# Keys for counting like edges: spread over the partitions by TensorE into PSUM, instead of loaded from HBM

## The chip, the cores and the metric

One core of one Trainium2 chip runs the whole program as a single launch. The metric is the time of one execution on the device, in microseconds (us).

## The reference, cut to what matters

Four graph layers, each with a residual, run on 6250 nodes with 128 features. `edge_index` holds 106250 edges (50000 pairs in both directions and a loop at each node), sorted by destination.

```python
edge_index = jnp.stack([src, dst])
h = jnp.maximum(_layernorm(x), 0.0)
x = x + L0(h, edge_index)      # an MLP on each edge gives its weight; degrees; a weighted sum of rows
h = jnp.maximum(_layernorm(x), 0.0)
x = x + L1(h, edge_index)      # two graph convolutions; segment_sum(h[src] * norm, dst)
h = jnp.maximum(_layernorm(x), 0.0)
x = x + L2(h, src, dst)        # message MLP, segment_sum(m[senders], receivers), update MLP
h = jnp.maximum(_layernorm(x), 0.0)
x = x + L3(h, edge_index)      # three graph convolutions
```

Layer 0 needs a value for each edge. The six sums of layers 1 to 3 are all over the same edges without a weight of their own, so the kernel builds a dense matrix once, how many edges lead from node s to node d, and multiplies by it six times.

## The kernel before, in words

**Tiles.** Edges lie 128 to a tile, on the partitions. 880 tile steps make 220 groups of four (`S = 4`, `GROUPS = 220`). For the count matrix the same edges are taken in 104 runs of 1024 edges, 832 tiles (`COLS`).

**The gather stage.** For each group GpSimd (POOL) issues four indirect DMAs that gather 128 rows each from `table` into a ring of six groups (`gather`, L715, `RING = 6`). Before it gathers group g it waits for `e_pre` of group g - 6, which `add_halves` on VectorE sets (L1373), and for SP's store of that ring slot. The edge MLP runs as a pipeline with fixed lags, written out for each engine. In step a VectorE does `write_weights(a - 4)` (L1386 to L1400), `reduce_logits(a - 3)` (L1377, L1381), `add_halves(a - 2)` and `write_onehots(a)` (L1365). TensorE does in step a `sum_degrees(a - 4)` (L1025, waits for `e_weight`, set by L1400), `dst_half(a - 1)` (L1011, after it loads four window numbers into registers) and `turn_onehots(a)` (L1002). ScalarE copies and applies the activations in between. Each engine works through its list in order.

**Counting like edges.** Edges of a tile that have the same source and destination must become one entry of the matrix. Each edge gets a key; for each of the 832 tiles `compare` (L1337) on VectorE compares the tile's row of 128 keys, the same row on all partitions, with the tile's column of keys, multiplies by a mask of weights and sums along the row. Compares are put into the gaps of `write_weights`, up to four in a step (`compare_for(g + 4, 1)`), and after `write_onehots`; step a has to finish all tiles that belong to group a, 832 / 220 = 3.78 a group. After every 32 tiles `dedupe` turns the counts into entries and places.

The rows of keys come from HBM: the key tile is turned by TensorE (L995), copied to SBUF (L1321) and stored as `key_list` (SP, L593); then 104 loads (`load_keys`, L512) read 1024 keys each and write them to all 128 partitions, 512 KB, into a ring of three (`key_row`, which the profile names by the memory it shares, `spare_sum`). SP issues the loads three groups ahead, in the queue in which it also stores gathered rows and one-hots and zeroes the matrix in HBM. The mask of weights lies in PSUM (`ps_weight`, L1323), the keys in SBUF.

**The scatters.** `scatter` (L723) on POOL adds the entries to the matrix `adj` with 832 indirect DMAs. The first ones stand between the gathers, four behind every third group from the 123rd on; the rest follow the last gather.

**After that** VectorE, ScalarE and TensorE finish layer 0 beside POOL's scatters. The dense sums (L1091) take the matrix in six sets of windows, each of which waits until the scatters that it needs have landed; SP loads the pieces, ScalarE and VectorE widen them, TensorE multiplies.

Of the kernel before, what the change touches and what calls it, by code (L numbers as in the profile page):

```python
# [4 lines left out]
P = 128  # L5
# [12 lines left out]
TC = -(-T // P)  # L18
# [5 lines left out]
SUMS = 4  # L24
LOW = 3
KEPT = 4
KEYS = 3
NORMS = 4
GROUPS = -(-STEPS // S)
KPAD = TPAD  # L30
# [7 lines left out]
MC = -(-NW // MB)  # L38
# [7 lines left out]
DB = -(-N // P)  # L46
# [6 lines left out]
RUN = 1024  # L53
RUN_TILES = RUN // P
# [3 lines left out]
COLS = RUNS * RUN_TILES  # L58
# [54 lines left out]
for u in range(len(UNITS)):  # L113
    if block_of(u):
        e, message = END[u], UNITS[u][0] == 1
# [11 lines left out]
CROSS = 6  # L127
# [7 lines left out]
def after(eng, sem, value):  # L135

    if value > 0:
        eng.wait_ge(sem, value)


def pipeline(count, stages):

    for at in range(count + max(lag for lag, _ in stages)):
        for lag, stage in stages:
            if 0 <= at - lag < count:
                stage(at - lag)


def build(nc, a, out):
    f32, i32, bf16, f16, f32r = mybir.dt.float32, mybir.dt.int32, mybir.dt.bfloat16, mybir.dt.float16, mybir.dt.float32r  # L150
    ALU, ACT, AX = mybir.AluOpType, mybir.ActivationFunctionType, mybir.AxisListType
# [4 lines left out]
    onehot_list = nc.dram_tensor("onehot_list", (GROUPS, P, S * P), bf16, kind="Internal").ap()  # L156
    low_list = nc.dram_tensor("low_list", (KPAD, P), bf16, kind="Internal").ap()
    edge_list = [nc.dram_tensor(n, (TPAD, P), i32, kind="Internal").ap() for n in ("src_list", "dst_list")]
    key_list = nc.dram_tensor("key_list", (KPAD, P), f32, kind="Internal").ap()
    adj = nc.dram_tensor("adj", (BLOCKS * P << ROW_BITS, 1), f16, kind="Internal").ap()  # L160
    x_list = nc.dram_tensor("x_list", (NB * P, D), f32, kind="Internal").ap()
    adj_rows = adj.rearrange("(w p r) o -> w p (r o)", p=P, r=1 << ROW_BITS)
# [1 line left out]
    with ExitStack() as ctx, ExitStack() as early:  # L164
# [3 lines left out]
        def sem(name):  # L168
            return ctx.enter_context(nc.semaphore(name))
# [8 lines left out]
        ident = sb("ident", [P, P])  # L178
# [7 lines left out]
        room = spare_sum[:, :, :].rearrange("p c j -> p (c j)").bitcast(f32)  # L186
# [20 lines left out]
        corner = room[:, at:at + P]  # L207
        assert at + P <= DB * P // 2

        key_row = room[:, 0:KEYS * RUN].rearrange("p (r t e) -> p r t e", r=KEYS, t=RUN_TILES)  # L210
        assert KEYS * RUN <= DB * P // 2

        slots = sb("slots", [P, SLOT_RING, P], f32r)
        w_mlp_cat = sb("w_mlp_cat", [P, 2 * MH])
# [24 lines left out]
        key = sb("key", [P, KPAD], f32, early)  # L239
# [4 lines left out]
        same = [sb(f"same{k}", [P, CROSS - 1 + k, P], bf16, early) for k in range(2)]  # L244
# [7 lines left out]
        first_weight = sb("first_weight", [P, CROSS, P], bf16, early)  # L252
# [17 lines left out]
        with ExitStack() as first:  # L270
# [6 lines left out]
            place_n = sb("place_n", [P, KPAD], i32, first)  # L277
            changed = sb("changed", [P, KPAD], bf16, first)
            late = sb("late", [P, SLOTS], f32, first)
        dst_nat = weight  # L280
        key_rows = place_n[:, :].bitcast(f32).rearrange("p (c j) -> p c j", c=TC)


        with ExitStack() as turned:
# [50 lines left out]
        ps = ctx.enter_context(nc.psum_tensor("ps", [P, 4096], f32))  # L335
        BANK = 512
# [1 line left out]
        ps_onehot_t = ps[:, 0:2 * BANK].bitcast(bf16).rearrange("p (r n) -> p r n", r=2)[:, :, 0:S * P].rearrange(  # L338
            "p r (s e) -> p r s e", s=S)

        ps_weight = ps[:, 2 * BANK:2 * BANK + CROSS * P].rearrange("p (t e) -> p t e", t=CROSS)
        ps_mlp = ps[:, 4 * BANK:6 * BANK].rearrange("p (r s m) -> p r s m", r=2, m=MH)
        ps_deg = ps[:, 6 * BANK:6 * BANK + NW * (PARTS + 1)]
        ps_inv = ps[:, 4 * BANK:6 * BANK].rearrange("p (r n) -> p r n", r=2)[:, :, 0:S * DB].rearrange("p r (s c) -> p r s c", s=S)
# [6 lines left out]
        ps_edges = ps[:, 4 * BANK:4 * BANK + 2 * TC * P].rearrange("p (e k) -> p e k", e=2)  # L351
        ps_changes = ps[:, 4 * BANK:6 * BANK].rearrange("p (h k) -> p h k", h=2)[:, :, 0:KPAD // 2]
        ps_runs = ps_changes
        ps_keys = ps[:, 4 * BANK:4 * BANK + KPAD]
        ps_carry_b = ps[:, 6 * BANK:6 * BANK + SLOTS]
        ps_carry_p = ps[:, 7 * BANK:7 * BANK + 1]
        ps_sum = [ps[:, k * BANK:k * BANK + HALVES * D] for k in range(3)]
# [36 lines left out]
        first_parts = sem("first_parts")  # L394
        node_taken = sem("node_taken")
# [29 lines left out]
        changed_set = sem("changed_set")  # L425
        runs_counted = sem("runs_counted")
        keys_set = sem("keys_set")
        keys_turned = sem("keys_turned")
        key_rows_set = sem("key_rows_set")
        keys_stored = sem("keys_stored")  # L430
        key_row_in = [sem(f"key_row_in{j}") for j in range(KEYS)]
        deduped = sem("deduped")
        deduping = sem("deduping")
        compared = sem("compared")
# [68 lines left out]

        def counted(g):
            return range(COLS * g // GROUPS, COLS * (g + 1) // GROUPS)

        def runs_begun(g):
            return [t // RUN_TILES for t in counted(g) if t % RUN_TILES == 0]

        def load_keys(eng, n):  # L510
            after(eng, compared, RUN_TILES * (n - KEYS + 1))
            eng.dma_start(key_row[:, n % KEYS, :, :].rearrange("p t e -> p (t e)"),  # L512
                          key_list[n * RUN_TILES:(n + 1) * RUN_TILES, :].rearrange("t e -> (t e)").partition_broadcast(P)
                          ).then_inc(key_row_in[n % KEYS], 16)

        def windows(g, engine):

# [41 lines left out]
        def _(sp):  # L559
# [22 lines left out]
            for i in range(MC):  # L582
# [6 lines left out]
                if i == STEPS_READ:  # L589
                    sp.wait_ge(low_set, 1)  # L590
                    sp.dma_start(low_list.rearrange("(c p) j -> p c j", p=P), low_b[:, :, :]).then_inc(low_stored, 16)
            sp.wait_ge(key_rows_set, 1)
            sp.dma_start(key_list.rearrange("(c p) j -> p c j", p=P), key_rows[:, :, :]).then_inc(keys_stored, 16)  # L593


            sp.wait_ge(keys_stored, 16)
            for g in range(3):
                for n in runs_begun(g):
                    load_keys(sp, n)
            sp.wait_ge(zero_set, 2)  # L600
            for g in range(GROUPS):
                rows_gathered(sp, g)
                sp.dma_start(h_rows[g].rearrange("p (s d) -> p s d", s=S), rows_0[:, g % RING, :, MH:MH + D]).then_inc(rows_kept[g % RING], 16)
                sp.wait_ge(onehots, g + 1)
                sp.dma_start(onehot_list[g].rearrange("p (s e) -> p s e", s=S), onehot_b[:, g % HELD, :, :]).then_inc(onehot_kept[g % HELD], 16)
                for n in runs_begun(g + 3) if g + 3 < GROUPS else ():
                    load_keys(sp, n)
                w = g // 2
                if g % 2 == 0 and w < DB:
                    if w > 0:  # L610
                        sp.dma_start(adj_rows[w, :, 0:w * P], zero16[:, 0:w * P]).then_inc(zeroed, 16)
                    sp.dma_start(adj_rows[w, :, w * P:(w + 1) * P], ident16[:, :]).then_inc(zeroed, 16)
                    if w < DB - 1:
                        sp.dma_start(adj_rows[w, :, (w + 1) * P:DB * P], zero16[:, 0:(DB - 1 - w) * P]).then_inc(zeroed, 16)
                elif g % 2 == 0 and w < BLOCKS:
                    sp.dma_start(adj_rows[w, :, 0:DB * P], zero16[:, :]).then_inc(zeroed, 16)
                if g == 2:
                    sp.dma_start(adj_rows[0, :, DUMP * P:(DUMP + 1) * P], zero16[:, 0:P]).then_inc(zeroed, 16)
# [21 lines left out]
            for n, (u, c0, c1) in enumerate(PIECES):  # L640
                q, w, u0, u1, kind = UNITS[u]
# [280 lines left out]
        def _(pe):  # L922
# [7 lines left out]
            for k in range(TC):  # L930
                for c in range(TC):
                    last = nc.tensor.matmul(ps_tile_t[:, k:k + 1], reached[:, c, k * P:(k + 1) * P], ones_b[:, 0:1],
                                            start=(c == 0), stop=(c == TC - 1))
# [34 lines left out]
            for e in range(2):  # L968
                for c in range(TC):
                    last = nc.tensor.transpose(ps_edges[:, e, c * P:(c + 1) * P], rows_n[:, e, c, :], ident[:, :])  # L970
# [3 lines left out]
            for k in range(2):  # L974
                first, last = k * (KPAD // 2), (k + 1) * (KPAD // 2)
# [9 lines left out]
            for k in range(2):  # L985
# [5 lines left out]
                last = nc.tensor.matmul(ps_runs[:, k, :], ones_b, zero16[:, 0:KPAD // 2].bitcast(bf16), start=False, stop=True)  # L991
            last.then_inc(runs_counted, 1)
            pe.wait_ge(keys_set, 1)
            for c in range(TC):
                last = nc.tensor.transpose(ps_keys[:, c * P:(c + 1) * P], key[:, c * P:(c + 1) * P], ident[:, :])  # L995
            last.then_inc(keys_turned, 1)

            def turn_onehots(g):
                pe.wait_ge(onehots, g + 1)
# [48 lines left out]
            pe.wait_ge(zero_set, 2)  # L1048
            add_no_degrees(True)
            pe.wait_ge(degrees_set, 1)  # L1050
            pipeline(GROUPS, [(4, sum_degrees), (1, dst_half), (0, turn_onehots)])
            add_no_degrees(False)
            pe.wait_ge(inverses_split, 1)
            pipeline(GROUPS, [(0, spread_inverses), (2, sum_rows)])
# [107 lines left out]
        def _(dve):  # L1162
            made = [0]

            def link(instruction):

                made[0] += 1
                instruction.then_inc(prep, 1)
                dve.wait_ge(prep, made[0])
# [147 lines left out]
            dve.wait_ge(runs_counted, 1)  # L1317
            by_half = key[:, :].rearrange("p (h k) -> p h k", h=2)
            nc.vector.scalar_tensor_tensor(by_half, ps_runs, float(1 << ROW_BITS), by_half, ALU.mult, ALU.add).then_inc(keys_set, 1)
            dve.wait_ge(keys_turned, 1)  # L1320
            nc.vector.tensor_copy(key_rows[:, :, :].rearrange("p c j -> p (c j)"), ps_keys).then_inc(key_rows_set, 1)  # L1321

            link(nc.vector.tensor_copy(ps_weight, first_weight[:, :, :]))  # L1323

# [2 lines left out]
            def compare():  # L1329
                t = due[0]  # L1330
                due[0] += 1
                n, r = t // RUN_TILES, t % RUN_TILES
                batch, i = n // S, n % S
                if r == 0:
                    dve.wait_ge(key_row_in[n % KEYS], 16 * (n // KEYS + 1))
                after(dve, compared, t - 1)
                nc.vector.scalar_tensor_tensor(same[r % 2][:, 0:1, :], key_row[:, n % KEYS, r:r + 1, :], key[:, t:t + 1],  # L1337
                                               ps_weight[:, CROSS - 1:CROSS, :], ALU.is_equal, ALU.mult,
                                               accum_out=count[:, batch % 2, r * S + i:r * S + i + 1]).then_inc(compared, 1)

                if t % BATCH == BEHIND and t > BATCH:
                    dedupe(batch - 1)
# [335 lines left out]
```

## Time and profile before

| | |
|---|---|
| median of 3 runs | 4355.72 us (4355.33 to 4358.36) |
| the profiled execution | 4359.57 us, span of its instructions 4357.8 us |
| busy in the span | TensorE 72%, VectorE 58%, POOL 54%, ScalarE 49% |
| mean granted clock of TensorE | 0.812 of full speed |
| moved by DMA | 954.67 MB |

The span runs from the first to the last instruction; the rest of the profiled time lies around it. A granted clock of 0.50 is 1.2 GHz, of 1.00 is 2.4 GHz. In the rows, L715 is line 715 of the kernel; "issue" is time in which an engine waited for nothing that the profile shows; POOL's spans are rough.

### The profile page before, as it was taken

To read this page: it belongs to the slowest core of one execution; us is meant where nothing else is said; L and a number is where in the kernel's file an instruction comes from. 1 tells how busy PE (TensorE), PEld (TensorE's weight loads), DVE (VectorE), ACT (ScalarE), POOL (GpSimd) and SP (SyncE) were. 2 spreads that over 40 slices of the span, in tenths; PEclk is the share of its full clock that TensorE was granted. 3 is DMA by queue.
4 is the path that set the end of the run, shared out by engine and by line. 5 is a ranking of instruction groups with operands and counts; after the bars stand their busy time and mean duration, and the time that the engine had idled before them with its cause. 6 is when DMAs were issued, how large, how long until landed. Compare 5 with 4: busy or idle time off the path is not lost.

```text
span 4357.8 us, 88025 instructions
## 1 busy us (share of the span) xinstructions
PE 3133.0 (72%) x26717; PEld 2896.7 (66%) x26717; DVE 2514.7 (58%) x11482; ACT 2145.4 (49%) x3978; POOL 2353.6 (54%) x2044
## 2 busy tenths in 40 slices
PE   4555555333333466666997739967999999999999
PEld 3343434222222355565996739967999999999999
DVE  6766666444444799997222223487666555555444
ACT  1222222111111355555996739855555666666665
POOL 3777777777777888888888888522111000000111
PEclk7555555555555699998998869999999999999999
DMA  4999997555555799995996759734666778777887
GB/s 128 345 379 360 370 360 216 140 139 133 136 139 141 171 235 233 234 233 106 233 254 154 187 97 228 221 100 142 227 228 230 233 255 257 242 254 255 260 277 228
DMA packets 628725, 954.67 MB, mean 219 GB/s; under 512 B 192650, under 2 KB 451057, under 8 KB 623152
## 3 DMA queue, kind: packets, MB, share of 16 engines
q1 hardware_dynamic: 451824, 840.25, 59.6%
q0 software_dynamic: 171904, 107.02, 14.7%
q8 instruction: 234, 3.83, 0.3%
q10 hardware_dynamic: 4544, 1.77, 0.2%
q14 instruction: 219, 1.79, 0.1%
HBM read 754.44 MB, written 194.32 MB: 218 GB/s over the span
## 4 chain that ended last, share of the span: by engine, by line
POOL 40%; PE 34%; issue 14%; DMA 7%; DVE 5%; SPq 1%; ACT 0%; POOLq 0%; DVEq 0%; ACTq 0%
PE ps L1091 29%; POOL adj L723 24%; POOL rows L715 15%; DMA adj<-count,place 4%; DMA spare_sum<-key_list 1%; PE ps L1133 1%; DMA h_rows<-rows 1%; PE ps L1145 1%; PE ps L1142 1%; PE ps L1106 1%; DMA rows<-table,src_of 1%; DVE summed_f L1525 0%; DVE norm_d L1572 0%; DMA x<-in_x 0%; PE ps L1119 0%
## 5 line engine op out<-in xcount | busy, mean ns | idle before, releaser
L1091 PE MATMUL ps<-tab,wide 128*128 128x256 f32 x14945 | 1936.5, 287 | 152.2 <-DVE summed_f L1525 127.4
L1091 PEld LDWEIGHTS ps<-tab,wide 128*128 128x128 f32 x14945 | 1840.8, 192 | 158.5 <-DVE summed_f L1525 131.1
L901 ACT CAST wide<-pieces 128x896 fp32r<-128x896 f16 x1497 | 1344.0, 939 | 536.0 <-PE ps L1091 386.1
L723 POOL DMA_INDIRECT adj<-count,place x832 | 1314.9, 1580 | 258.3 <-issue 243.1
L715 POOL DMA_INDIRECT rows<-table,src_of x880 | 845.8, 961 | 317.9 <-issue 261.3
L1657 DVE CAST wide<-pieces 128x896 fp32r<-128x896 f16 x603 | 368.4, 623 | 250.1 <-PE ps L1091 249.2
L757 POOL DMA_DIRECT2D out<-x_rows x49 | 26.8, 546 | 887.9 <-DVE x_rows L1622 880.0
L1337 DVE SCALAR_TENSOR_TENSOR same<-spare_sum,key,ps 128x128 bf16<-128x128 f32 x832 | 281.8, 340 | 362.3 <-DMA spare_sum<-key_list 362.3
L1011 PE MATMUL ps<-dst_mlp,onehot_t 128*128 x2640 | 367.7, 232 | 154.9 <-DVE pre L1373 77.2
L1025 PE MATMUL ps<-weight_parts,onehot_b 128*128 128x4 bf16 x880 | 131.1, 185 | 420.4 <-DVE weight_parts L1400 405.2
L1011 PEld LDWEIGHTS ps<-dst_mlp,onehot_t 128*128 128x128 bf16 x2640 | 275.8, 104 | 236.9 <-issue 177.5
L1025 PEld LDWEIGHTS ps<-weight_parts,onehot_b 128*128 128x128 bf16 x880 | 92.0, 105 | 497.2 <-issue 476.2
L836 ACT ACTIVATE onehot<-plain,norm 128x128 f32<-128x128 bf16 x880 | 281.0, 390 | 226.9 <-DVE norm L1443 225.6
L1629 DVE TENSOR_SCALAR slots<-window_iota_b,deg 103x128 fp32r<-103x128 bf16 x294 | 86.1, 293 | 482.5 <-PE ps L1106 482.5
L803 ACT COPY onehot_t<-ps 128x512 bf16<-128x512 bf16 x220 | 128.9, 586 | 458.1 <-PE ps L1002 454.0
L755 POOL DMA_DIRECT2D x_list<-x_rows x98 | 53.4, 545 | 504.3 <-DVE norm_d L1517 319.1
L1043 PE MATMUL ps<-rows,onehot 128*128 128x128 f32 x1760 | 263.9, 295 | 1.8 <-ACT onehot L836 1.7
L813 ACT ACTIVATE tanh_half<-logit,half_b 128x4 f32<-128x4 f32 x220 | 65.5, 298 | 405.4 <-DVE logit L1381 404.3
L1002 PE MATMUL ps<-ident_b,onehot_b 128*128 128x128 bf16 x880 | 129.9, 302 | 158.5 <-DVE onehot_b L1365 158.5
L1034 PE MATMUL ps<-inv_parts,low_t 128*128 128x49 bf16 x2640 | 109.5, 188 | 172.6 <-DVE low_t L1429 172.2
L1043 PEld LDWEIGHTS ps<-rows,onehot 128*128 128x128 f32 x1760 | 226.1, 201 | 2.3 <-ACT onehot L836 2.1
L1034 PEld LDWEIGHTS ps<-inv_parts,low_t 128*128 128x128 bf16 x2640 | 86.1, 98 | 212.3 <-DVE low_t L1429 200.4
(256 smaller groups left out, 3905.4 us busy)
## 6 DMA issues: line engine op xcount, KB each, us to landing
pieces<-adj SPq DMA_DIRECT2D x527, 448.0 KB
pieces<-adj SPq DMA_DIRECT2D x297, 672.0 KB
h_rows<-rows SPq DMA_DIRECT2D x220, 256.0 KB
rows<-h_rows SPq DMA_DIRECT2D x220, 256.0 KB
spare_sum<-key_list SPq DMA_DIRECT2D x104, 512.0 KB
pieces<-adj SPq DMA_DIRECT2D x155, 224.0 KB
onehot_list<-onehot_b SPq DMA_DIRECT2D x220, 128.0 KB
low_row<-low_list SPq DMA_DIRECT2D x220, 128.0 KB
```

Of the source, the lines that this page charges most:

```text
L715: nc.gpsimd.indirect_dma_start(out=rows_0[:, g % RING, s, :], out_offset=None, in_=table[:, :], in_offset=bass.IndirectOffsetOnAxis(ap=src ...
L723: nc.gpsimd.indirect_dma_start(out=adj[:, :], out_offset=bass.IndirectOffsetOnAxis(ap=place[:, k:k + 1], axis=0), in_=count16[:, k:k + 1], ...
L836: last = nc.scalar.activation(onehot[:, g % SUMS, s, :], plain[:, g % KEPT, s, :], ACT.Copy, scale=norm[:, g % NORMS, s:s + 1])
L901: nc.scalar.copy(to, of).then_inc(cast_act, 1)
L1002: last = nc.tensor.transpose(ps_onehot_t[:, g % 2, s, :], onehot_b[:, g % HELD, s, :], ident_b[:, :])
L1011: last = nc.tensor.matmul(ps_mlp[:, g % 2, s, :], onehot_t[:, g % 2, s, :], dst_mlp[:, bass.ds(window[s], 1), part, :].rearrange("p o m -> ...
L1025: last = nc.tensor.matmul(ps_deg[:, bass.ds(window[s] * (PARTS + 1), PARTS + 1)], onehot_b[:, g % HELD, s, :], weight_parts[:, g % 2, s, : ...
L1034: last = nc.tensor.matmul(ps_inv[:, g % 2, s, :], low_t[:, g % 2, s, :], inv_parts[:, part, :], start=part == 0, stop=part == PARTS - 1)
L1043: last = nc.tensor.matmul(products[:, g % SUMS, s, :], onehot[:, g % SUMS, s, :], rows[:, g % RING, s, :], start=True, stop=True)
L1091: last = nc.tensor.matmul(ps_sum[u % 3], wide[:, t % SUB_RING, c - c0, :], tab[q % 2][:, c, :, :].rearrange("p t d -> p (t d)"), start=(c ...
L1337: nc.vector.scalar_tensor_tensor(same[r % 2][:, 0:1, :], key_row[:, n % KEYS, r:r + 1, :], key[:, t:t + 1], ps_weight[:, CROSS - 1:CROSS, ...
L1657: nc.vector.tensor_copy(to, of).then_inc(cast_dve, 1)
```

## The change

Rows of keys are no longer turned, stored and loaded. TensorE makes each row where it is needed: a transpose of the tile's column of keys, read with step 0 as if it were 128 equal columns, writes the row to all 128 partitions of PSUM. Four tiles make a batch in one PSUM bank (`KEY_BATCH`), three banks a ring (`KEY_RING`). `spread_keys` is the last stage of TensorE's pipeline step and makes the batches up to the end of the next step's group; the first batch is made ahead of the pipeline. `compare` waits for its batch, and reads the keys from PSUM and the mask from SBUF, the other way round than before.

```diff
@@ constants and tiles
-KEYS = 3
+KEY_BATCH = 4
+KEY_RING = 3
-    key_list = nc.dram_tensor("key_list", (KPAD, P), f32, kind="Internal").ap()
-        key_row = room[:, 0:KEYS * RUN].rearrange("p (r t e) -> p r t e", r=KEYS, t=RUN_TILES)
-        key_rows = place_n[:, :].bitcast(f32).rearrange("p (c j) -> p c j", c=TC)
-        ps_weight = ps[:, 2 * BANK:2 * BANK + CROSS * P].rearrange("p (t e) -> p t e", t=CROSS)
+        ps_key = [ps[:, b * BANK:(b + 1) * BANK].rearrange("p (t e) -> p t e", t=KEY_BATCH) for b in (2, 3, 7)]
@@ SP
-            sp.wait_ge(key_rows_set, 1)
-            sp.dma_start(key_list.rearrange("(c p) j -> p c j", p=P), key_rows[:, :, :]).then_inc(keys_stored, 16)
-            sp.wait_ge(keys_stored, 16)
-            for g in range(3):
-                for n in runs_begun(g):
-                    load_keys(sp, n)
...
-                for n in runs_begun(g + 3) if g + 3 < GROUPS else ():
-                    load_keys(sp, n)
@@ TensorE
             pe.wait_ge(keys_set, 1)
-            for c in range(TC):
-                last = nc.tensor.transpose(ps_keys[:, c * P:(c + 1) * P], key[:, c * P:(c + 1) * P], ident[:, :])
-            last.then_inc(keys_turned, 1)
+            pe.wait_ge(first_parts, MC)
+            pe.wait_ge(node_taken, MC)
+            batches = [0]
+            def spread_keys(g):
+                while batches[0] * KEY_BATCH < min(COLS, COLS * (g + 2) // GROUPS):
+                    b = batches[0]
+                    batches[0] += 1
+                    after(pe, compared, KEY_BATCH * (b - KEY_RING + 1))
+                    for i in range(KEY_BATCH):
+                        t = b * KEY_BATCH + i
+                        last = nc.tensor.transpose(ps_key[b % KEY_RING][:, i, :], key[:, t:t + 1].to_broadcast([P, P]), ident[:, :])
+                    last.then_inc(keys_spread, 1)
+            spread_keys(-1)
...
-            pipeline(GROUPS, [(4, sum_degrees), (1, dst_half), (0, turn_onehots)])
+            pipeline(GROUPS, [(4, sum_degrees), (1, dst_half), (0, turn_onehots), (0, spread_keys)])
@@ VectorE
-            dve.wait_ge(keys_turned, 1)
-            nc.vector.tensor_copy(key_rows[:, :, :].rearrange("p c j -> p (c j)"), ps_keys).then_inc(key_rows_set, 1)
-            link(nc.vector.tensor_copy(ps_weight, first_weight[:, :, :]))
...
-                if r == 0:
-                    dve.wait_ge(key_row_in[n % KEYS], 16 * (n // KEYS + 1))
+                if t % KEY_BATCH == 0:
+                    dve.wait_ge(keys_spread, t // KEY_BATCH + 1)
                 after(dve, compared, t - 1)
-                nc.vector.scalar_tensor_tensor(same[r % 2][:, 0:1, :], key_row[:, n % KEYS, r:r + 1, :], key[:, t:t + 1],
-                                               ps_weight[:, CROSS - 1:CROSS, :], ALU.is_equal, ALU.mult,
+                nc.vector.scalar_tensor_tensor(same[r % 2][:, 0:1, :], ps_key[t // KEY_BATCH % KEY_RING][:, t % KEY_BATCH:t % KEY_BATCH + 1, :], key[:, t:t + 1],
+                                               first_weight[:, CROSS - 1:CROSS, :], ALU.is_equal, ALU.mult,
```

## Rows read from the trace of the kernel before

**Rows 1.** Groups by line: busy, mean ns of one, idle time before and its releasers.
```profile
L723 POOL DMA_INDIRECT adj<-count,place x832 | 1314.9, 1580 | 258.3 <-issue 243.1 <-DMA adj<-count,place 15.2
L715 POOL DMA_INDIRECT rows<-table,src_of x880 | 845.8, 961 | 317.9 <-issue 261.3 <-DMA table<-acc 42.1 <-DVE pre L1373 10.2
...
L1337 DVE SCALAR_TENSOR_TENSOR same<-spare_sum,key,ps 128x128 bf16<-128x128 f32 x832 | 281.8, 340 | 362.3 <-DMA spare_sum<-key_list 362.3
```

**Rows 2.** L715 alone by windows: window, length, POOL busy (count), PEclk, DMA share, GB/s.
```profile
200.00:250.00 50.00, 37.92 (x40) 0.50 1.05 380
...
800.00:850.00 50.00, 23.83 (x25) 0.50 0.55 140
```

**Rows 3.** TensorE's timeline, then the chain that ended last: start, us, what.
```profile
2608.14 15.45 PE L1091 MATMUL ps<-tab,wide 128*128 128x256 f32 x105 [65.94 <-DVE summed_f L1525]
...
2736.67 4.03 DMA pieces<-adj
...
2742.26 14.33 PE ps L1091 x105
```

**Rows 4.** Timeline of the start: start, us, engine, line, operation, idle before.
```profile
117.37 1.75 PE L995 MATMUL ps<-ident,key 128*128 128x128 f32 x7 [12.75 <-DVE key L1319]
...
128.22 0.35 DVE L1337 SCALAR_TENSOR_TENSOR same<-spare_sum,key,ps 128x128 bf16<-128x128 f32 x1 [6.12 <-DMA spare_sum<-key_list]
...
130.75 0.41 DVE L1373 TENSOR_TENSOR pre<-ps,rows 128x256 f32<-128x256 f32 x1
...
131.44 0.95 POOL L715 DMA_INDIRECT rows<-table,src_of  x1 [8.10 <-DVE pre L1373]
```

**Rows 5.** Four f32 transposes of layer 0's nodes, twice, in TensorE's timeline.
```profile
58.14 1.12 PE L943 MATMUL ps<-ident,spare_sum 128*128 128x128 f32 x4 [1.61 <-DVE spare_sum L1234]
...
81.38 0.66 PE L943 MATMUL ps<-ident,spare_sum 128*128 128x128 f32 x4 [1.61 <-DVE spare_sum L1234]
```

**Rows 6.** Windows, all engines: length, PE, PEld, DVE, ACT, POOL, PEclk, DMA, GB/s.
```profile
58.00:60.00 2.00, 1.86 (x9) 1.86 (x10) 1.13 (x4) 1.23 (x2) 0.00 (x0) 0.50 0.76 204
81.00:83.00 2.00, 1.55 (x12) 1.36 (x12) 1.90 (x6) 1.23 (x2) 0.00 (x0) 1.00 0.71 196
...
130.00:650.00 520.00, 287.28 (x2097) 211.36 (x2095) 355.71 (x2229) 137.35 (x364) 393.52 (x411) 0.50 1.03 371
```

**Rows 7.** A stationary operand read with step 0, in the timeline of the start.
```profile
100.05 0.19 PEld L981 LDWEIGHTS ps<-weight,ident 128*128 128x128 f32 x1 [0.19 <-issue]
```

**Rows 8.** TensorE's timeline from 300 to 312 us.
```profile
301.17 0.59 PE L1025 MATMUL ps<-weight_parts,onehot_b 128*128 128x4 bf16 x4 [1.96 <-DVE weight_parts L1400]
302.80 1.67 PE L1011 MATMUL ps<-dst_mlp,onehot_t 128*128 x12 [1.04 <-DVE pre L1373]
304.37 0.58 PE L1002 MATMUL ps<-ident_b,onehot_b 128*128 128x128 bf16 x4
304.89 0.66 PE L1025 MATMUL ps<-weight_parts,onehot_b 128*128 128x4 bf16 x4
```

**Rows 9.** VectorE's timeline of the same stretch.
```profile
300.85 0.16 DVE L1400 TENSOR_TENSOR weight_parts<-rest,weight_parts 128x4 bf16<-128x4 f32 x1
...
302.76 0.34 DVE L1337 SCALAR_TENSOR_TENSOR same<-spare_sum,key,ps 128x128 bf16<-128x128 f32 x1
...
303.86 0.34 DVE L1337 SCALAR_TENSOR_TENSOR same<-spare_sum,key,ps 128x128 bf16<-128x128 f32 x1
...
304.14 0.17 DVE L1400 TENSOR_TENSOR weight_parts<-rest,weight_parts 128x4 bf16<-128x4 f32 x1
```

**Rows 10.** TensorE's timeline from 1003 to 1010 us.
```profile
1008.01 0.59 PE L1025 MATMUL ps<-weight_parts,onehot_b 128*128 128x4 bf16 x4
1009.08 0.98 PE L1011 MATMUL ps<-dst_mlp,onehot_t 128*128 x7 [0.48 <-ACT onehot_t L803]
```

**Rows 11.** Timeline about 1468 us: a scatter beside a long VectorE instruction.
```profile
1467.17 6.68 DVE L1423 TENSOR_TENSOR h<-h,dinv 128x6272 f32<-128x6272 f32 x1
1468.50 6.79 POOL L723 DMA_INDIRECT adj<-count,place  x1 [0.30 <-issue]
```

More of the change, by code:

```diff
@@ L208, in build @@
         assert at + P <= DB * P // 2
-        key_row = room[:, 0:KEYS * RUN].rearrange("p (r t e) -> p r t e", r=KEYS, t=RUN_TILES)
-        assert KEYS * RUN <= DB * P // 2
         slots = sb("slots", [P, SLOT_RING, P], f32r)
@@ L353, in build @@
         ps_runs = ps_changes
-        ps_keys = ps[:, 4 * BANK:4 * BANK + KPAD]
         ps_carry_b = ps[:, 6 * BANK:6 * BANK + SLOTS]
@@ L427, in build @@
         keys_set = sem("keys_set")
[L428 to L431, printed above, removed]
+        keys_spread = sem("keys_spread")
         deduped = sem("deduped")
@@ L505, in counted @@
             return range(COLS * g // GROUPS, COLS * (g + 1) // GROUPS)
[L507 to L514, printed above, removed]
         def windows(g, engine):
```

## The prediction, made before the changed kernel ran

> **What bounds the kernel now.** I read the groups by line first, for who works and who waits. In the first 2.8 ms GpSimd (POOL) issues 880 gathers (L715) and 832 scatters (L723), and almost all of its idle time before them is "issue", about 0.3 us that stands between any two of them; only 10.2 us of the gathers' waits name a VectorE result, and 15.2 us of the scatters' waits name an earlier scatter [rows 1]. Four gathers make a group: (845.8 + 261.3) / 880 x 4 = 5.03 us. The gathers by windows say the same: 40 in 50 us, 0.95 us each, while the DMA engines are full, and 0.95 us each again when they are half busy [rows 2]. So POOL issues at its own pace. From the 123rd group on, four scatters stand behind every third group, so a group takes (3 x 5.03 + 4 x 1.87) / 3 = 7.5 us (1.87 from L723's row, (1314.9 + 243.1) / 832).
>
> The chain of waits and TensorE's idle time say what that pace is worth. TensorE stands for 65.9 us before the dense work of one set of windows, and at 2736.7 us the last but one set's pieces still hang on a scatter; from 2742.3 us TensorE is the chain to the end [rows 3]. A microsecond that POOL gains or loses before 2733 us arrives at the end whole; nothing else in the first stage does.
>
> VectorE's compares wait 362.3 us for the key loads [rows 1]. That is the wait that the change removes, but VectorE has time to spare there: it only has to return a ring slot to POOL in time. There is one place where it did not: the timeline of the start shows the first compare 6.12 us late, `add_halves(0)` behind it at 130.75, and the seventh group's gather 8.10 us late [rows 4].
>
> **What goes, step by step.** The seven transposes into rows, the copy of the rows, the copy of the weights into PSUM, the store of the key list and 104 loads of 0.5 MB leave. Before the first compare the new path is: key set, one batch of four transposes (about 1.1 us, below), compare. I follow the start by its rows: the transposes of the old path run from 117.37, so the first batch is there by 118.5; three compares, the next one-hots and four compares bring VectorE to about 121.5, and TensorE's first `dst_half` ends near 122.6. `add_halves(0)` is then done at about 123.1 instead of 131.2, and the gather that stood 8.10 us stands the usual 0.30. Gain: 7.8 us, all of it POOL's. Against nothing gained (if the one-hots come late) that is the upper end too, for there is no other wait of POOL to remove. SP's queue also loses the loads and their waits on `compared`; SP's stores and zeroings were not late for POOL, so I cost that at nothing.
>
> **What comes.** 832 transposes of 128x128 f32, four to a batch, in TensorE's queue. The trace has the same operation twice: four of L943 take 1.12 us at a granted clock of 0.50 and 0.66 us at 1.00 [rows 5, 6]. The whole gather stage runs at 0.50, with TensorE busy 287 of 520 us [rows 6], so a batch costs 1.12 us. That the stationary operand is read with step 0 I cost at nothing: L981 loads such a column in 0.19 us, as dense f32 loads take [rows 7].
>
> By busy time this fits easily: 3.78 keys a group, 1.06 us more in 5.03, on an engine that is 55% busy. What matters is the order. Step a of the three pipelines is, for VectorE, `write_weights(a-4)` with the compares of group a inside it, then `reduce_logits`, `add_halves(a-2)`, `write_onehots(a)`; for TensorE it is `sum_degrees(a-4)`, `dst_half(a-1)`, `turn_onehots(a)` and now `spread_keys(a)`, last. `spread_keys(a)` covers the keys up to the end of group a+1 and no further. So VectorE's compares of step a+1 wait for the end of TensorE's step a, and TensorE's step a begins with a wait for VectorE's `write_weights` of step a. Before, keys came from a DMA and nothing closed this ring; after, every group has to go round it once. Behind the waiting compare stands the rest of `write_weights`, and TensorE's next step waits for that.
>
> Once round, from rows of steps in which TensorE waited at `sum_degrees`:
> - L1400's end (301.01) to L1025: 0.16 [rows 8, 9].
> - L1025 to L1011: 1.63 at 301 us, 1.07 at 1008 us [rows 8, 10]. Between them lies the load of the window numbers into registers; it is the longer where the DMA engines are full. The key loads are some 27 MB of the 193 MB that move in that stage (52 of 104 loads; 371 GB/s x 520 us), so I take 1.30.
> - L1011 to L1002: 1.57, and L1002 to the next work behind it: 0.52 [rows 8].
> - the batch: 1.12 [rows 5].
> - from the compare that had to wait to the end of L1400: 0.45 if it is the last of the four (303.86 to 304.31), 1.55 if it is the first (302.76 to 304.31) [rows 9]. Keys per group and batch drift against each other, so all four occur alike: 1.00.
>
> Sum 5.67 us. Of 220 groups 12 bring no new batch (832 / 4 = 208); there the ring is open and about 2 us come back, 0.1 a group: 5.57 us, against POOL's 5.03. VectorE falls behind, the six-deep ring of gathered rows is used up after some ten groups (its slack at the start is small: the late gather of rows 4 is where it begins), and then POOL waits in every group until the scatters slow it to 7.5 us a group at the 123rd. 0.54 x 113 = 61 us lost, 7.8 gained: 53 us slower. Beyond the 123rd group 7.5 us cover the ring, and without that cover the other 97 groups would cost another 52 us. On the profiled execution (4359.6 us) that gives 4413; the median of the three runs is 4355.7, so I predict **4409 us**. Ends of the uncertain terms: the register load at 1.07 takes 26 us off, at 1.63 adds 37; a batch 0.1 cheaper (the old path's seven took 1.75 us, a quarter each [rows 4]) is 11 us. That makes 4375 to 4450 for this case.
>
> **Rivals.** *The ring closes under POOL's pace, and only the gain is seen.* It does so if once round is under 5.03, 0.54 less than my sum. The mechanism is the clock: the batches fill TensorE's gaps, and if the granted clock goes to 2.4 GHz the batch is 0.66, and `dst_half` and `turn_onehots` shrink too: in the ratio 0.66 / 1.12 they lose 0.86, and the ring is about 4.3 us. Then 4355.7 - 7.8 = 4348 us. For it: TensorE goes from 55% to some 70% busy. Against it: where the steps of before follow one another without a wait (301.17 to 305.55) TensorE is as busy as that, and the clock stayed at 0.50. The Trainium skill, "TensorE: Matmul & The Clock Gate", Part 1, has the clock released by how busy the engine has been, which would give 4348; Part 4 of the same page has transposes not counted as busy in that way, which would give 4409. I give this case, with any other reason that the ring be shorter than I think, 0.14.
>
> *The DMA engines were the limit, and 27 MB less in a full stage pays.* At 371 GB/s that is 73 us, 4283. The Trainium skill, "DMA: Bandwidth & Descriptors", section "Issuing engines are not separate DMA queues", lets all queues share the same engines, and by it the gathers might gain. The rows speak against it: a gather takes the same 0.95 us under full and half load [rows 2]. 0.02.
>
> *The new compare holds POOL up.* Its weights now lie in SBUF, and VectorE work on SBUF can stop POOL: the scatter beside L1423 takes 6.79 us instead of 1.58 [rows 11]. If each compare did, 3.78 x 0.34 = 1.3 us a group, 220 groups, some 280 us, 4635. But L1423 has both operands in SBUF; the compare keeps one in PSUM, as `add_halves` has in each group without showing in the gathers' 0.96 us. 0.04.
>
> **How the numbers follow.** My case 0.78, hidden 0.14, DMA 0.02, POOL held up 0.04, something else 0.02. About 0.2%, 8.7 us, is what a measurement here tells from no change; a gain of 7.8 lies just inside it, so I share the hidden case 0.10 same and 0.04 faster, and add the DMA case and the rest. Faster 0.07, same 0.11, slower 0.82. To leave out no more than 2 in 10 the range must reach down to the hidden case: 4346 to 4450; between 4350 and 4375 I expect little.
>
> **What would show it.** Right: compares wait for TensorE's batches in most groups; POOL's gathers wait for L1373, some 0.5 us a group up to about 760 us, with 35 to 37 gathers in 50 us instead of 40; the 8.10 us wait is gone; the first scatter starts some 50 us later, and the end is as much later. Wrong: 40 gathers in 50 us throughout; or a granted clock above 0.5 between 130 and 700 us; or longer gathers (over 1.0 us) without a wait. The prediction fails if TensorE gets through its step sooner than the terms say, or if VectorE's compares find their batch there.

## The result and the profile after

| | before | after |
|---|---|---|
| median of 6 runs | 4355.52 us | 4406.04 us (4403.36 to 4411.61) |
| the profiled execution, span | 4359.57, 4357.8 us | 4406.05, 4404.3 us |
| moved by DMA | 954.67 MB | 899.78 MB |
| mean granted clock of TensorE | 0.812 | 0.81 |

The ratio is 1.0118, with a 95% interval of 1.0105 to 1.0131: the change costs 50 us. Read the profile from the end to the cause.

The chain that ended last in the profile after, its shares by line (PE is TensorE, DVE VectorE):

```profile
PE ps L1080 30%; POOL adj L699 21%; POOL rows L691 10%; DMA adj<-count,place 4%; PE ps L1000 4%; PE ps L982 2%; DVE same L1322 1%; PE ps L1122 1%; PE ps L991 1%; DVE pre L1358 1%; DMA pieces<-adj 1%; DVE scaled L1362 1%; PE ps L1134 1%; PE ps L1131 1%; PE ps L1095 1%
```

Scatters (now L699), gathers (L691) and dense sums (L1080) are in it as was forecast. New beside them stand L982, the batch; L1322, the compare; L1000, `dst_half`; L991, `turn_onehots`; L1358, `add_halves`. Their shares together are 9% of 4404 us, some 400 us, while the gathers' share fell from 15% to 10%: for a good part of the gather stage the chain now runs through TensorE and VectorE, and no longer along POOL's queue alone.

The groups by line after, to be held against [rows 1]:

```profile
L699 POOL DMA_INDIRECT adj<-count,place x832 | 1312.5, 1577 | 258.4 <-issue 238.8
L691 POOL DMA_INDIRECT rows<-table,src_of x880 | 842.1, 957 | 368.7 <-issue 239.6
...
L1322 DVE SCALAR_TENSOR_TENSOR same<-ps,key,first_weight 128x128 bf16<-128x128 f32 x832 | 285.2, 344 | 364.2 <-PE ps L982 364.2
```

The gather still takes 0.96 us and the compare 0.34. What grew is the idle time before the gathers, 317.9 to 368.7 us, though their "issue" part fell. The compare's wait has nearly the same size as before, 364.2 for 362.3 us, but another releaser: a batch of TensorE instead of a load. So the size of a wait does not tell what it costs; whom its releaser waits for does. POOL's waits by releaser (us in all, times, the longest) show the other end of it:

```profile
POOL rows L691 <- issue: 239.6, 785, 0.5
POOL adj L699 <- issue: 238.8, 781, 0.6
POOL rows L691 <- DVE pre L1358: 89.1, 90, 2.7
```

Before, 10.2 us of the gathers' waits named `add_halves` [rows 1]; now 89.1 us, in 90 times, 0.99 us each. About 0.30 us of each is the gap that stands before any gather, so some 62 us are new.

L691 by windows after (window, length, POOL busy with count, granted clock, DMA share, GB/s) stands against [rows 2]:

```profile
200.00:250.00 50.00, 33.04 (x36) 0.50 0.82 284
250.00:300.00 50.00, 35.62 (x38) 0.50 0.86 293
...
500.00:550.00 50.00, 32.05 (x34) 0.50 0.78 274
...
800.00:850.00 50.00, 22.92 (x24) 0.50 0.45 107
```

34 to 39 gathers in 50 us instead of 40 up to the 123rd group; behind it, 24 for 25. Where the time went is best seen from the starts of the gathers in the two profiled executions:

| first gather of group | before, us | after, us | after less before |
|---|---|---|---|
| 0 | 91.30 | 88.02 | -3.3 |
| 6 (the late one of [rows 4]) | 131.44 | 120.72 | -10.7 |
| 10 | 151.59 | 141.22 | -10.4 |
| 123 | 722.64 | 771.36 | +48.7 |
| first scatter | 727.83 | 776.39 | +48.6 |
| last scatter | 2784.56 | 2829.38 | +44.8 |

Between groups 10 and 123 the pace is (722.64 - 151.59) / 113 = 5.05 us a group before and (771.36 - 141.22) / 113 = 5.58 after: 59 us lost. From group 0 to 6, 40.1 us became 32.7: 7.4 us gained. The first gather itself stands ahead of all that the change touches; between the profiled executions of this study it moves from 85.1 to 92.7 us, so the 3.3 us lie within that spread and are not put down to the change. From the first scatter on the loss is carried to the end.

The start after, TensorE's, VectorE's and POOL's timelines (start, us, what, idle before):

```profile
115.59 1.12 PE L982 MATMUL ps<-ident,key 128*128 128x128 f32 x4 [12.56 <-DVE key L1308]
...
116.75 0.35 DVE L1322 SCALAR_TENSOR_TENSOR same<-ps,key,first_weight 128x128 bf16<-128x128 f32 x1 [0.56 <-PE ps L982]
...
120.03 0.42 DVE L1358 TENSOR_TENSOR pre<-ps,rows 128x256 f32<-128x256 f32 x1 [0.62 <-PE ps L1000]
...
120.72 0.94 POOL L691 DMA_INDIRECT rows<-table,src_of  x1 [0.43 <-DVE pre L1358]
```

Key set, one batch, compare: the gather that stood 8.10 us [rows 4] stands 0.43.

TensorE's timeline after, from 300 us, holds two rounds of the ring whole:

```profile
300.35 0.59 PE L1014 MATMUL ps<-weight_parts,onehot_b 128*128 128x4 bf16 x4 [1.80 <-DVE weight_parts L1385]
302.10 1.72 PE L1000 MATMUL ps<-dst_mlp,onehot_t 128*128 x12 [1.16 <-DVE pre L1358]
303.72 0.59 PE L991 MATMUL ps<-ident_b,onehot_b 128*128 128x128 bf16 x4
304.10 1.06 PE L982 MATMUL ps<-ident,key 128*128 128x128 f32 x4
306.75 0.59 PE L1014 MATMUL ps<-weight_parts,onehot_b 128*128 128x4 bf16 x4 [1.60 <-DVE weight_parts L1385]
307.82 1.61 PE L1000 MATMUL ps<-dst_mlp,onehot_t 128*128 x12 [0.48 <-DVE pre L1358]
309.33 0.58 PE L991 MATMUL ps<-ident_b,onehot_b 128*128 128x128 bf16 x4
309.71 1.06 PE L982 MATMUL ps<-ident,key 128*128 128x128 f32 x4
312.09 0.60 PE L1014 MATMUL ps<-weight_parts,onehot_b 128*128 128x4 bf16 x4 [1.32 <-DVE weight_parts L1385]
```

And VectorE's of the same stretch:

```profile
300.04 0.16 DVE L1385 TENSOR_TENSOR weight_parts<-rest,weight_parts 128x4 bf16<-128x4 f32 x1
...
305.20 0.35 DVE L1322 SCALAR_TENSOR_TENSOR same<-ps,key,first_weight 128x128 bf16<-128x128 f32 x1 [3.15 <-PE ps L982]
...
306.43 0.17 DVE L1385 TENSOR_TENSOR weight_parts<-rest,weight_parts 128x4 bf16<-128x4 f32 x1
...
310.81 0.35 DVE L1322 SCALAR_TENSOR_TENSOR same<-ps,key,first_weight 128x128 bf16<-128x128 f32 x1 [1.88 <-PE ps L982]
...
311.77 0.16 DVE L1385 TENSOR_TENSOR weight_parts<-rest,weight_parts 128x4 bf16<-128x4 f32 x1
```

Follow one round: `write_weights` ends (300.20), `sum_degrees` begins (300.35), `dst_half`, `turn_onehots`, the batch ends (305.16), the compare that waited for it begins (305.20), `write_weights` ends (306.60), `sum_degrees` begins (306.75). TensorE waits for VectorE and VectorE for TensorE, one after the other, and neither is busy all the time. (The bracket before L1000 names `add_halves`, which had ended at 301.31. The load of the window numbers into registers fills 1.05 of its 1.16 us; the profile does not count it as busy, and its size is taken up below.) TensorE is busy 64% and VectorE 61% of the stretch from 130 to 650 us (length, PE, PEld, DVE, ACT, POOL, granted clock, DMA share, GB/s; against [rows 6]):

```profile
130.00:650.00 520.00, 330.69 (x2208) 249.90 (x2208) 316.77 (x1959) 128.50 (x326) 354.59 (x373) 0.50 0.83 287
```

### The profile page after: what moved, and what is told of

It reads as the page before. It is cut to its first block, busy times and chain, and to the rows that moved or that the text cites. A ratio compares the mean times of both kernels' runs of the same rounds, so it can differ in the third digit from the quotient of the medians.

```text
span 4404.3 us, 89673 instructions
## 1 busy us (share of the span) xinstructions
PE 3308.5 (75%) x27542; PEld 3040.7 (69%) x27542; DVE 2526.2 (57%) x11480; ACT 2156.0 (49%) x3978; POOL 2346.8 (53%) x2044
## 2 busy tenths in 40 slices
DMA packets 612843, 899.78 MB, mean 204 GB/s; under 512 B 190970, under 2 KB 448481, under 8 KB 607264
## 4 chain that ended last, share of the span: by engine, by line
PE 41%; POOL 32%; issue 13%; DVE 8%; DMA 5%; ACT 1%; SPq 0%; POOLq 0%; DVEq 0%; ACTq 0%
PE ps L1080 30%; POOL adj L699 21%; POOL rows L691 10%; DMA adj<-count,place 4%; PE ps L1000 4%; PE ps L982 2%; DVE same L1322 1%; PE ps L1122 1%; PE ps L991 1%; DVE pre L1358 1%; DMA pieces<-adj 1%; DVE scaled L1362 1%; PE ps L1134 1%; PE ps L1131 1%; PE ps L1095 1%
## 5 line engine op out<-in xcount | busy, mean ns | idle before, releaser
L1080 PE MATMUL ps<-tab,wide 128*128 128x256 f32 x14945 | 1936.9, 287 | 149.3 <-DVE summed_f L1510 127.8
L1080 PEld LDWEIGHTS ps<-tab,wide 128*128 128x128 f32 x14945 | 1841.3, 192 | 155.5 <-DVE summed_f L1510 129.9
L699 POOL DMA_INDIRECT adj<-count,place x832 | 1312.5, 1577 | 258.4 <-issue 238.8
L691 POOL DMA_INDIRECT rows<-table,src_of x880 | 842.1, 957 | 368.7 <-issue 239.6
L1322 DVE SCALAR_TENSOR_TENSOR same<-ps,key,first_weight 128x128 bf16<-128x128 f32 x832 | 285.2, 344 | 364.2 <-PE ps L982 364.2
L1000 PE MATMUL ps<-dst_mlp,onehot_t 128*128 x2640 | 364.7, 232 | 139.5 <-DVE pre L1358 97.0
L1000 PEld LDWEIGHTS ps<-dst_mlp,onehot_t 128*128 128x128 bf16 x2640 | 274.5, 104 | 220.0 <-issue 161.6
L1014 PEld LDWEIGHTS ps<-weight_parts,onehot_b 128*128 128x128 bf16 x880 | 91.5, 104 | 384.9 <-issue 362.3
L991 PE MATMUL ps<-ident_b,onehot_b 128*128 128x128 bf16 x880 | 129.8, 302 | 188.4 <-DVE onehot_b L1350 187.7
L1358 DVE TENSOR_TENSOR pre<-ps,rows 128x256 f32<-128x256 f32 x220 | 91.9, 418 | 251.2 <-DMA rows<-table,src_of 247.9
```

Of the source, the lines that this page charges most:

```text
L691: nc.gpsimd.indirect_dma_start(out=rows_0[:, g % RING, s, :], out_offset=None, in_=table[:, :], in_offset=bass.IndirectOffsetOnAxis(ap=src ...
L699: nc.gpsimd.indirect_dma_start(out=adj[:, :], out_offset=bass.IndirectOffsetOnAxis(ap=place[:, k:k + 1], axis=0), in_=count16[:, k:k + 1], ...
L991: last = nc.tensor.transpose(ps_onehot_t[:, g % 2, s, :], onehot_b[:, g % HELD, s, :], ident_b[:, :])
L1000: last = nc.tensor.matmul(ps_mlp[:, g % 2, s, :], onehot_t[:, g % 2, s, :], dst_mlp[:, bass.ds(window[s], 1), part, :].rearrange("p o m -> ...
L1014: last = nc.tensor.matmul(ps_deg[:, bass.ds(window[s] * (PARTS + 1), PARTS + 1)], onehot_b[:, g % HELD, s, :], weight_parts[:, g % 2, s, : ...
L1080: last = nc.tensor.matmul(ps_sum[u % 3], wide[:, t % SUB_RING, c - c0, :], tab[q % 2][:, c, :, :].rearrange("p t d -> p (t d)"), start=(c ...
```

## The experiments

Theory: the ring sets the pace. The rivals: TensorE's added work costs by itself; POOL or VectorE suffers from the new operands of the compare; or what the loads' leaving did decides something. The first four kernels of the table ran on one chip (median of before there 4357.23 us), the last three on another (4353.57); a ratio is taken over the rounds, and so isn't quite that of the two medians. "Pace" is worked out as above, from the starts of groups 10 and 123; "start" is from the first gather of group 0 to that of group 6 (before: 5.05 and 40.1 us; after: 5.58 and 32.7).

| kernel | median, us | ratio to before (95%) | pace, us | start, us |
|---|---|---|---|---|
| batch a group earlier | 4346.59 | 0.9976 (0.9965 to 0.9986) | 5.06 | 33.4 |
| batch first in the step | 4346.29 | 0.9974 (0.9963 to 0.9984) | 5.05 | 32.4 |
| batch earlier, 104 loads back | 4349.40 | 0.9978 (0.9969 to 0.9987) | 5.05 | 33.5 |
| before, with dead batches | 4359.59 | 1.0004 (0.9995 to 1.0013) | 5.06 | 40.1 |
| each batch twice | 4490.84 | 1.0315 (1.0298 to 1.0332) | 6.34 | 33.9 |
| compare out of `write_weights` | 4342.98 | 0.9969 (0.9958 to 0.9980) | 5.05 | 32.3 |
| `dst_half` of two parts | 4349.58 | 0.9990 (0.9980 to 1.0000) | 5.10 | 32.5 |

**The batch one group earlier.** The same transposes, but `spread_keys` covers the keys of one group more, so that a compare finds its batch there.

```diff
-                while batches[0] * KEY_BATCH < min(COLS, COLS * (g + 2) // GROUPS):
+                while batches[0] * KEY_BATCH < min(COLS, COLS * (g + 3) // GROUPS):
```

> The changed kernel, with one number other: batches are made up to the end of the group after the next, one group further ahead. Same work in the same queue. Theory (the ring of VectorE's write_weights, TensorE's step and the batch closes once a group and is longer than POOL's four gathers): the compare finds its batch there, the ring is open, POOL goes at its own 5.03 to 5.05 us a group. The 0.52 us a group over 113 groups (59 us between the tenth and the 123rd group in the trace of the changed kernel) come back, the gain at the start stays: about 4347 us, 0.2% under the kernel before. Rival 1 (TensorE simply has too much to do in a step): 4406, as changed. Rival 2 (the new form of the compare holds POOL up): 4406.

Measured 4346.59 us. All of the loss is gone and the gain of the start stays. TensorE does more in the same stretch than in the changed kernel, 71% busy, and POOL has its 411 indirect DMAs of [rows 6] back (there the fifth pair counts POOL's):

```profile
130.00:650.00 520.00, 368.35 (x2537) 286.90 (x2536) 366.24 (x2262) 140.04 (x369) 395.00 (x411) 0.50 0.93 321
```

**The batch first in TensorE's step.** Nothing is made earlier by the program's count; only the place in TensorE's queue changes, ahead of its wait for `write_weights`.

```diff
-            pipeline(GROUPS, [(4, sum_degrees), (1, dst_half), (0, turn_onehots), (0, spread_keys)])
+            pipeline(GROUPS, [(0, spread_keys), (4, sum_degrees), (1, dst_half), (0, turn_onehots)])
```

> The changed kernel with only the order in TensorE's step changed: the batches come first in the step, ahead of sum_degrees, instead of last. Theory: the batches no longer stand behind the wait for write_weights of the same step, so the ring is open and the time is that of making them one group further ahead, about 4347 us. Both rivals (too much work on TensorE; compare holds POOL up): 4406.

Measured 4346.29 us, as the first. What VectorE waits for has turned round. `add_halves` by line from 140 to 720 us in the changed kernel:

```profile
L1358 DVE TENSOR_TENSOR pre<-ps,rows 128x256 f32<-128x256 f32 x104 | 43.1, 414 | 0.0
```

and here:

```profile
L1358 DVE TENSOR_TENSOR pre<-ps,rows 128x256 f32<-128x256 f32 x118 | 49.7, 421 | 167.0 <-DMA rows<-table,src_of 148.0 <-PE ps L1000 18.5
```

In the changed kernel `add_halves` never waits: its rows lie there long since, and POOL waits for it. Here it waits 148 us for rows that POOL is still gathering, and POOL hardly waits for it (0.9 us in three times from 100 to 800 us). That is how a stage looks when POOL leads it.

**The batch earlier, and loads of the old size back.** As the first, and SP again issues 104 loads of 512 KB, spread over 128 partitions, into the place of the old key rows, in step with the compares; nobody reads them.

```diff
+        def load_idle(eng, n):
+            after(eng, compared, RUN_TILES * (n - 2))
+            after(eng, idle_in[n % 3], 16 * (n // 3))
+            eng.dma_start(idle_row[:, n % 3, :], a["x"][n * RUN_TILES:(n + 1) * RUN_TILES, :].rearrange("t e -> (t e)").partition_broadcast(P)
+                          ).then_inc(idle_in[n % 3], 16)
...
+                for n in runs_begun(g):
+                    load_idle(sp, n)
...
-                while batches[0] * KEY_BATCH < min(COLS, COLS * (g + 2) // GROUPS):
+                while batches[0] * KEY_BATCH < min(COLS, COLS * (g + 3) // GROUPS):
```

> As the kernel that makes batches one group further ahead, but 104 loads of 512 KB that nothing uses are put back into SP's queue, broadcast from rows of x to the place where the key rows lay. Theory: POOL issues at its own pace whatever the DMA engines carry, so the loads cost nothing while nobody waits for them: the same time as without them within 0.1%, about 4347 us, though the granted clock stays 0.50 and the DMA share goes back to about 1.0. Rival (the DMA engines were a limit of the gathers): some 30 to 70 us more than without the loads.

Measured 4349.40 us, within the interval of the first. The DMA engines are full again, and POOL does as many indirect DMAs:

```profile
130.00:650.00 520.00, 366.31 (x2520) 283.48 (x2519) 363.42 (x2257) 141.88 (x367) 393.08 (x411) 0.50 1.03 370
```

So the 55 MB less were worth 3 us by the two medians and 1 us by the two ratios, which the intervals do not tell from nothing. The Trainium skill, "DMA: Bandwidth & Descriptors", section "Issuing engines are not separate DMA queues", has the queues of all engines share one set of DMA engines. The gathers here lose nothing by the traffic beside them: POOL does 411 indirect DMAs in that stretch at a DMA share of 1.03 as at 0.93.

**The kernel before, with dead batches.** The same 832 transposes, last in TensorE's step, into a PSUM bank that nobody reads; keys still come by loads.

```diff
+                    for i in range(4):
+                        t = b * 4 + i
+                        nc.tensor.transpose(ps_dead[:, i, :], key[:, t:t + 1].to_broadcast([P, P]), ident[:, :])
...
-            pipeline(GROUPS, [(4, sum_degrees), (1, dst_half), (0, turn_onehots)])
+            pipeline(GROUPS, [(4, sum_degrees), (1, dst_half), (0, turn_onehots), (0, dead_batches)])
```

> The kernel before, with the same 832 transposes added last in TensorE's steps, into a bank that nobody reads: TensorE's work of the change without the wait of a compare for it. Key rows still come from HBM. Theory (it is the ring, not the work): 4355 us as before, within 0.2%; TensorE's busy time up by some 180 us. Rival 1 (too much work on TensorE): about 4406, as changed.

Measured 4359.59 us, no change. TensorE is 64 us busier than in [rows 6] and nobody is later:

```profile
130.00:650.00 520.00, 351.56 (x2500) 279.86 (x2498) 357.95 (x2231) 139.60 (x367) 393.96 (x411) 0.50 1.03 372
```

The work alone costs nothing that the interval shows; what costs is that somebody waits for it at that place.

**Each batch twice.**

```diff
-                    for i in range(KEY_BATCH):
+                    for i in [*range(KEY_BATCH)] * 2:
```

> The changed kernel with each batch of four transposes made twice before its signal. Theory: each batch stands in the ring, so once round gets 4 x 0.226 = 0.90 us longer in the 208 of 220 groups that bring one, 0.85 a group; over 113 groups 97 us: about 4503 us. The ring (6.4 us) is still under the 7.5 us of the groups beyond the 123rd, so nothing more is lost there. Rival 1 (TensorE's busy share is the limit): it is at 64% in this stage and would be at some 75%, so much less, under 4430. Rival 2 (compare holds POOL up): 4406, as changed.

Measured 4490.84 us, under what was expected: the pace grew by 0.76 us a group, not 0.85; x 113 = 86 us, which is what the median grew over that of the changed kernel (4490.84 - 4406.04 = 85). From the batch's start to the next `sum_degrees` it took 3.19 us for 2.33 (mean, 140 to 720 us), 0.86 more a batch; in 208 of 220 groups that is 0.81 a group, and the stretches to `dst_half` and to `turn_onehots` were 0.03 and 0.02 shorter. The granted clock was not quite 0.50 here:

```profile
130.00:650.00 520.00, 357.39 (x2263) 287.00 (x2262) 279.94 (x1731) 115.00 (x295) 310.41 (x329) 0.52 0.74 253
```

It rose to 1.00 for five short stretches, and no transpose of a batch began in one of them, so the price of a batch is one at 0.50. The same transposes that cost nothing in the kernel before are paid here one for one. POOL's waits from 130 to 760 us, first of the changed kernel:

```profile
POOL rows L691 <- DVE pre L1358: 88.1, 87, 2.7
```

and with each batch twice:

```profile
POOL rows L691 <- DVE pre L1358: 160.3, 94, 3.5
```

**The compare out of `write_weights`.** The four lines `compare_for(g + 4, 1)` between the parts of `write_weights` are left out; all compares stand behind `write_onehots`, where the kernel before already puts those that are left over. The batch stays last in TensorE's step.

```diff
-                compare_for(g + 4, 1)
                 dve.wait_ge(splitting, g * 4 + 1)
...
-                compare_for(g + 4, 1)
                 dve.wait_ge(splitting, g * 4 + 2)
...
-                compare_for(g + 4, 1)
                 dve.wait_ge(splitting, g * 4 + 3)
...
-                compare_for(g + 4, 1)
                 dve.wait_ge(splitting, g * 4 + 4)
```

> The changed kernel with no compare inside write_weights; all compares of a group follow write_onehots. TensorE's queue is untouched, compares still wait for the batches. Theory: the ring is cut on VectorE's side, because the rest of write_weights no longer stands behind a waiting compare; VectorE's own step gets some 0.5 us longer, about 4.2, which still fits into POOL's 5.05: about 4347 to 4352 us. Rivals 1 and 2 (TensorE's work; compare holds POOL up): 4406.

Measured 4342.98 us, the fastest here: 0.31% under the kernel before and, by the two ratios, 1.5% under the changed one. The ring is opened on VectorE's side, and it opens as well.

**`dst_half` of two parts.** It leaves out the third of three parts of the destination half of the MLP, 4 of 12 matmuls in a group; a part of the step that the change did not touch.

```diff
-                    for part in range(PARTS):
+                    for part in range(PARTS - 1):
...
-                                                start=(part == 0), stop=(part == PARTS - 1))
+                                                start=(part == 0), stop=(part == PARTS - 2))
```

> The changed kernel, and dst_half multiplies two of the three parts of its operand (the third, smallest part of the destination's half of the edge MLP is left out). dst_half was not touched by the change and costs the kernel before nothing. Theory: everything in the ring counts alike; four matmuls fewer take 4 x 0.127 = 0.51 us off once round, which brings the measured 5.58 a group to about 5.07, at POOL's pace: about 4350 us. Rival 2 (compare holds POOL up): 4406. A reading in which only the transposes or the compare matter: 4406.

Measured 4349.58 us, a pace of 5.10. From `dst_half` to `turn_onehots` it now takes 1.05 us (mean) for 1.58: 0.53 off the 5.58 of a group would be 5.05, and 5.10 came. POOL's waits for `add_halves` from 130 to 760 us fell from 88.1 us to the following:

```profile
POOL rows L691 <- DVE pre L1358: 12.0, 23, 1.0
```

Of work that was there before the change, a third taken away brings back nearly the whole loss: every member of the ring counts, not only the new one. (The same was not taken out of the kernel before.) Compares still wait 193 us for batches in that stretch, so the ring and POOL are here about level.

## Why the prediction was right, step by step, and what was off in it

**POOL's pace.** Right: gather and scatter took what they took (957 and 1577 ns for 961 and 1580), and of the 48.6 us lost by the first scatter all but some 2 to 4 arrived at the end.

**The start.** 7.8 us were said, 7.4 measured in the changed kernel, 6.3 to 7.8 in the six that spread keys. The late gather stands 0.43 us, not 0.30.

**A batch, and the step 0.** 1.12 was taken; a batch costs 1.12 in the start and 1.06 in the ring, where its first load lies behind `turn_onehots`. The operand read with step 0 costs nothing beside that.

**The ring's terms** (means of about 100 steps, 140 to 720 us):

| term | said, us | measured, us |
|---|---|---|
| `sum_degrees` to `dst_half`, with the register load | 1.30 | 1.42 (1.04 to 2.13) |
| `dst_half` to `turn_onehots` | 1.57 | 1.58 |
| `turn_onehots` to the batch | 0.52 | 0.38 |
| batch, VectorE's tail, start of `sum_degrees` | 1.12 + 1.00 + 0.16 | 2.33 |
| sum | 5.67 | 5.71 |
| a group, after 12 steps without a batch | 5.57 | 5.58 |

The sum hit closer than its terms, and that is luck. Three of them were mis-sized: the stretch with the register load by 0.12, the gap before the batch by 0.14 the other way, batch and tail together by 0.05. The 1.30 lay between two single steps, 1.63 and 1.07, and in the second TensorE had not waited at `sum_degrees` [rows 10]. The kernel before had the better source: from 140 to 720 us the same stretch takes 1.45 in the mean of 119 steps (1.03 to 2.60) at a DMA share of 1.01, so at 0.83 only 0.03 of it went. Doubling the batch, shortening `dst_half`, and three ways of opening the ring each moved the pace by about what the ring asks, so its cause is shown, and not only argued.

**The slack.** The ring of gathered rows was used up by about the tenth group, as said: 59 us were lost over the 113 groups that follow, 61 forecast.

**The cover behind the 123rd group.** It held: the delay is 48.7 us at the 123rd group and 46.6 at the last group. That it would cost another 52 us without the scatters wasn't tried.

**The sum.** 61 - 7.8 = 53 was said, 59.1 - 7.4 = 51.7 is what the two stretches give, and the medians differ by 50.5.

**The rivals.** The clock stayed at 0.50 from 130 to 650 us in every kernel but the one with each batch twice, where its mean was 0.52. That the DMA engines were the limit, worth 73 us, is excluded by the loads put back; that the compare holds POOL, by the gathers' 957 ns and by the kernels in which the same compares run at POOL's old pace. The hidden case could be measured too, since the experiments with an open ring are just that: sized 4348 us, a gain of 7.8, they came at 4343 to 4349, 7.8 to 10.9 us under the medians beside them and 0.22 to 0.31% by the ratios, a little beyond the 0.2% within which the hidden case was counted for the most part. Three of the four intervals hold a gain of 7.8 us (0.9982) too; what the fourth has beyond it isn't explained.

**What would show it.** The signs came, with two sizes off: the gathers in 50 us were 34 to 39, not 35 to 37, and the wait for `add_halves` stands 90 times at 0.99 us, rather than in every group at half a microsecond more than usual.

## What to carry to other kernels

When a producer moves from a DMA to an engine's queue, draw what that queue waits for: if its step begins with a wait for the consumer, the two engines form a ring, and its length, not their busy time, is compared with the pace of the stage. The length is added up from the rows of the kernel before, member by member, with the gaps, and over many steps where a member's length varies as the register load's does. And the ring is opened for nothing by making the piece one step earlier, by putting it ahead of the queue's wait, or by moving the consumer out of the stretch that others wait for.

## What the runs showed of the hardware

In the two kernels that open the ring by TensorE's queue, TensorE is 71% busy over 520 us (368 of 520, for 55% in [rows 6]), and the granted clock stayed at 0.50, the 1.2 GHz level, where the second window of [rows 6] has 1.00. With each batch twice TensorE is a little less busy, 69% (357 of 520 us), and there the clock rose to 1.00, the 2.4 GHz level, five times, each time within 0.2 us of the end of a doubled batch, 1.9 us of transposes behind one another. The Trainium skill, "TensorE: Matmul & The Clock Gate", Part 4, has transposes not counted as busy in the way that matmuls are. The 0.50 of the first two kernels agrees with that, the five rises speak against it, and no run here separates the transposes from the short matmuls around them.

Four f32 transposes whose stationary operand is one column read with step 0 take 1.06 us back to back at that clock, so a row of 128 keys is put on all 128 partitions for 0.27 us of TensorE and no traffic. The load of four window numbers into registers takes a median of 0.33 us from 1030 to 1400 us, at DMA shares of 0.54 in the kernel before and 0.44 in the changed one. From 140 to 720 us it takes 0.50 in the changed kernel at a share of 0.83 and 0.70 in the kernel before at 1.01, with single loads up to 1.90. But it does not follow the share step by step: with the batch a group earlier it is 0.81 at 0.90, and 0.80 with the loads back at 1.01. The stretch from `sum_degrees` to `dst_half` is 0.72 to 0.73 us longer than its load in the mean of either kernel, so the load sets it.
